# Up products of two expert stages in three fp32r terms, with expert numbers read behind them

**Trace summary.** One profiled execution on the slowest core, in us unless ns is written; L12 is line 12 of the kernel. 1 busy time (PEld: TensorE's weight loads), 2 busy tenths in 40 slices (PEclk: granted clock), 3 DMA queues, 4 the chain that ended last, 5 costly groups with the idle time before them and its releaser, 6 DMA issues.

```text
span 727.5 us, 12637 instructions
## 1 busy us (share of the span) xinstructions
PE 552.2 (76%) x3824; PEld 439.4 (60%) x3825; DVE 419.6 (58%) x1347; ACT 232.4 (32%) x481; POOL 325.3 (45%) x511
## 2 busy tenths in 40 slices
PE   2677776777508999937789999999999761688880
PEld 1455555555306887825587887888779760355550
DVE  3667666877312333156767797988878434243443
ACT  1344554344213334502314324142342111133330
POOL 6222654453551444512242557456574656054451
PEclk9888888678558999958999999999999985699995
DMA  1662446500011122010000001000004000122216
GB/s 38 269 193 85 143 152 256 217 18 16 16 41 44 52 64 65 26 44 15 15 1 16 1 17 30 2 15 7 7 15 175 16 15 29 34 64 62 68 36 173
DMA packets 33625, 46.42 MB, mean 64 GB/s; under 512 B 6422, under 2 KB 27805, under 8 KB 30896
## 3 DMA queue, kind: packets, MB, share of 16 engines
q1 hardware_dynamic: 28464, 36.43, 15.2%
q0 software_dynamic: 5120, 9.47, 3.8%
HBM read 22.62 MB, written 24.36 MB: 65 GB/s over the span
## 4 chain that ended last, share of the span: by engine, by line
PE 39%; DVE 20%; issue 17%; POOL 12%; DMA 5%; ACT 4%; SPq 1%; POOLq 1%; DVEq 0%; ACTq 0%
PE ps L1813 6%; PE ps L1140 5%; PE ps L1645 4%; DVE o L1411 3%; DVE mx L836 3%; PE ps L986 3%; POOL xe L655 3%; PE ps L1828 2%; POOL y_lo L1267 2%; PE ps L1581 2%; DMA emb<-in_embed,ids_s 2%; PE ps L1570 2%; PE ps L1650 2%; PE ps L1130 2%; DMA xe<-xe 2%
## 5 line engine op out<-in xcount | busy, mean ns | idle before, releaser
L655 POOL DMA_INDIRECT xe<-xs,slot_u x64 | 64.8, 1013 | 21.1 <-issue 17.5
L1645 PE MATMUL ps<-y_hi,w_hi 128*128 128x256 f32 x256 | 66.0, 295 | 6.0 <-ACT y_hi L1531 5.9
L1267 POOL TENSOR_TENSOR y_lo<-yT,y_hi 128x512 fp32r<-128x512 f32 x32 | 41.7, 1315 | 60.9 <-ACT y_hi L1531 60.7
L1692 POOL DMA_INDIRECT y<-yo,dst_u x40 | 38.8, 971 | 57.4 <-DVE dst_u L1754 51.0
L1225 POOL DMA_INDIRECT y<-ye,dst_u x40 | 39.1, 977 | 53.7 <-DVE dst_u L1206 42.6
L1645 PE MATMUL ps<-y_hi,w_lo 128*128 128x256 f32 x256 | 62.9, 283 | 0.0
L1531 ACT ACTIVATE y_hi<-yT 128x512 fp32r<-128x512 f32 x32 | 20.2, 631 | 119.3 <-DVE yT L1440 119.3
L1645 PEld LDWEIGHTS ps<-y_hi,w_hi 128*128 128x128 f32 x256 | 49.2, 192 | 8.6 <-ACT y_hi L1531 5.5
L986 PE MATMUL ps<-xT,w_rep 128*128 128x256 f32 x128 | 45.0, 511 | 12.2 <-DVE xT L807 11.6
L928 ACT ACTIVATE hi_t<-ps,bias_lo,lo_rows 128x256 fp32r<-128x256 f32 x64 | 31.9, 561 | 64.5 <-PE ps L986 64.4
L1168 ACT ACTIVATE hT<-ps,b_p 128x320 f32<-128x320 f32 x64 | 33.7, 527 | 58.2 <-PE ps L1130 57.6
(11 more groups left out here) (248 smaller groups left out, 1335.9 us busy)
## 6 DMA issues: line engine op xcount, KB each, us to landing
xe<-zeros SPq DMA_DIRECT2D x10, 1024.0 KB, 3.9
xe<-xe SPq DMA_DIRECT2D x8, 325.0 KB, 3.0
xt<-xe SPq DMA_DIRECT2D x40, 65.0 KB, 1.8
y<-zeros SPq DMA_DIRECT2D x2, 1024.0 KB, 3.9
w1e<-in_w1e SPq DMA_DIRECT2D x2, 1024.0 KB, 5.0
w2e<-in_w2e SPq DMA_DIRECT2D x2, 1024.0 KB, 5.2
w<-in_w SPq DMA_DIRECT2D x2, 1024.0 KB, 6.1
yy<-y SPq DMA_DIRECT2D x16, 128.0 KB, 2.2
```

What stands on the lines that cost most here:

```text
L655: pool.indirect_dma_start(out=rows, out_offset=bass.IndirectOffsetOnAxis(ap=slot_u[:, p, s, k:k + 1], axis=0), in_=xs[:, p, s, k], in_offs ...
L1267: pool.tensor_tensor(y_lo[:, 2 * m:2 * m + 2], yT[:, 2 * m:2 * m + 2], y_hi[:, 2 * m:2 * m + 2].bitcast(F32), ALU.subtract).then_inc(*QC_P ...
L1645: pe.matmul(ps[:, 3 + n, 0:L], w[:, hd, n * P:(n + 1) * P], y_hi[:, hd], start=(hd == 0 and w is not w1_lo), stop=False)
```

**Timings so far.**

- median of 3 runs: 733.41 us
- profiled execution, its own time: 729.34 us
- profiled execution, span: 727.5 us
- TensorE busy: 552.2 us, 76%
- VectorE busy: 419.6 us, 58%
- GpSimd busy: 325.3 us, 45%
- ScalarE busy: 232.4 us, 32%
- mean granted TensorE clock: 0.87
- share of the chain that ended last: TensorE, VectorE, issue, GpSimd: 39%, 20%, 17%, 12%

**Computes.**

```python
h = tok(x, embed)                                    # [8, 256, 128]
h = h + softmax_attention(layernorm(h))              # layer 0
h = h + moe0(layernorm(h))
h = h + linear_attention(layernorm(h))               # layer 1, with a 1024 -> 512 -> 128 feature MLP
h = h + moe1(layernorm(h))

# moe0: 8 experts, top 2, capacity 640 slots per expert
hid = gelu(einsum('ecd,edf->ecf', expert_in, W1) + b1)     # d 128, f 512
out = einsum('ecf,efd->ecd', hid, W2) + b2                 # weighted and summed per token
# moe1: 8 experts, top 2, no capacity
y = (silu(x @ w_gate[e]) * (x @ w_up[e])) @ w_down[e]      # hidden 256
```

**Change tried.** Both expert stages compute the up product x w as three fp32r products, x_hi w_hi + x_hi w_lo + x_lo w_hi, in place of one fp32 product. The first layer splits an expert's weights on VectorE and its tokens on ScalarE (high) and VectorE (low). The second layer's weights are loaded at the start of its attention and split there, one expert per batch, on ScalarE and GpSimd. The expert numbers are read behind the up products, into one of two register sets. The first layer's token rows have their index and weight columns copied aside, so that the next load into the buffer waits for the token turn only.

```diff
 # first layer: loads, TensorE, ScalarE, VectorE
-                sp.wait_ge(*EX_DD.at(e - 2, "weighted b"))
+                sp.wait_ge(*EX_TD.at(e - 2, "xT tail"))
...
-                pe.wait_ge(*EX_TD.at(e, "xT tail"))
-                pe.wait_ge(*EX_W.at(e, "b1"))
+                pe.wait_ge(*EX_TD.at(e, "lo"))
+                pe.wait_ge(*EX_W.at(e, "w1 lo"))
...
-                    pe.matmul(ps[:, 2 + n % 4, 0:HALF], w1_p[:, p, f * P:(f + 1) * P],
-                              xeT[:, p, half * HALF:(half + 1) * HALF], start=True, stop=True)\
+                    pe.matmul(out, w_hi, xe_hi[:, p, cols], start=True, stop=False)
+                    pe.matmul(out, w_lo, xe_hi[:, p, cols], start=False, stop=False)
+                    pe.matmul(out, w_hi, xe_lo[:, p, cols], start=False, stop=True)\
...
+            def high(e, p, u):
+                act.wait_ge(*EX_TD.at(e, "xT tail"))
+                act.activation(xe_hi[:, p], xeT[:], ACT.Identity).then_inc(*EX_TA.step("hi"))
...
-            skewed(act, [(up, 1)], E)
+            skewed(act, [(up, 1), (high, 0)], E)
...
-                dve.tensor_copy(w1_p[:, p:p + 1], w1e[:, bass.ds(e, 1)]).then_inc(*EX_W.step("w1"))
+                dve.tensor_copy(w1e_hi[:, p:p + 1], w1e[:, bass.ds(e, 1)]).then_inc(*EX_W.step("w1 hi"))
...
+                dve.tensor_tensor(w1e_lo[:, p:p + 1], w1e[:, bass.ds(e, 1)], w1e_hi[:, p:p + 1].bitcast(F32),
+                                  ALU.subtract).then_inc(*EX_W.step("w1 lo"))
...
+                dve.tensor_copy(xe_meta[:, p], xe[:, p, :, D:]).then_inc(*EX_TD.step("meta"))
...
+                dve.wait_ge(*EX_TA.at(e, "hi"))
+                dve.tensor_tensor(xe_lo[:, p], xeT[:], xe_hi[:, p].bitcast(F32), ALU.subtract)\
+                   .then_inc(*EX_TD.step("lo"))
 # second layer's attention: loads, GpSimd, ScalarE
+            sp.dma_start(wgu[:, 0:E // 2], a["wgu"][:, 0:E // 2]).then_inc(ld_wgu, 16)
+            sp.dma_start(wgu[:, E // 2:], a["wgu"][:, E // 2:]).then_inc(ld_wgu, 16)
...
-            sp.wait_ge(*QB_PE.at(B - 1, "s1"))
-            sp.dma_start(wgu[:, 0:E // 2], a["wgu"][:, 0:E // 2]).then_inc(ld_wf, 16)
-            sp.dma_start(wgu[:, E // 2:], a["wgu"][:, E // 2:]).then_inc(ld_wf, 16)
...
+            def split(b, p, u):
+                e = bass.ds(b, 1)
+                pool.wait_ge(*WG_ACT.at(b, "hi"))
+                pool.tensor_tensor(wgu_lo[:, e], wgu[:, e], wgu_hi[:, e].bitcast(F32), ALU.subtract)\
+                    .then_inc(*WG_POOL.step("lo"))
...
-            skewed(pool, [(masks, 1), (rows_of, 4), (first_norm, 0), (low((0, 1)), 2), (norm_outputs, 1),
+            skewed(pool, [(masks, 1), (rows_of, 4), (first_norm, 0), (split, 2), (low((0, 1)), 2), (norm_outputs, 1),
...
+            def split(b, p, u):
+                if isinstance(b, int) and b == 0:
+                    act.wait_ge(ld_wgu, N_WGU)
+                act.activation(wgu_hi[:, bass.ds(b, 1)], wgu[:, bass.ds(b, 1)], ACT.Identity)\
+                   .then_inc(*WG_ACT.step("hi"))
...
-            skewed(act, [(scores(0), 1), (values(1), 1), (scores(1), 1), (high((0, 1)), 2), (high((2,)), 2),
+            skewed(act, [(scores(0), 1), (values(1), 1), (scores(1), 1), (split, 2), (high((0, 1)), 2), (high((2,)), 2),
 # second layer's experts: VectorE, ScalarE, TensorE
-                dve.tensor_copy(xtT[:].rearrange("p i t -> p (i t)"), ps[:, 0, 0:2 * P])\
-                   .then_inc(*FT_DVE.step("xT"))
+                dve.wait_ge(*FT_ACT.at(t, "hi"))
+                dve.tensor_tensor(xt_lo[:].rearrange("p i t -> p (i t)"), ps[:, 0, 0:2 * P],
+                                  xt_hi[:].rearrange("p i t -> p (i t)").bitcast(F32), ALU.subtract)\
+                   .then_inc(*FT_DVE.step("lo"))
...
-            skewed(dve, [(hidden(0), 1), (turn, 0), (hidden(1), 1), (down, 2)], NPAIR, peeled=2)
+            skewed(dve, [(hidden(0), 1), (hidden(1), 1), (turn, 0), (down, 2)], NPAIR, peeled=2)
...
-            skewed(act, [(hidden, 1), (turn, 1)], NPAIR)
+            def high(t, p, u):
+                act.wait_ge(*FT_PE.at(t, "xT"))
+                act.activation(xt_hi[:].rearrange("p i t -> p (i t)"), ps[:, 0, 0:2 * P], ACT.Identity)\
+                   .then_inc(*FT_ACT.step("hi"))
+
+            skewed(act, [(hidden, 1), (high, 0), (turn, 1)], NPAIR)
...
+            sets = [[pe.alloc_register(f"expert{n}_{i}") for i in range(6)] for n in range(2)]
...
-                pe.load(regs, tab_e[0:1, bass.ds(first, 3), :].rearrange("p t i -> p (t i)"))
+                if p == 0:
+                    pe.load(sets[looks[0] % 2], tab_e[0:1, bass.ds(t + 2, 3), :].rearrange("p t i -> p (t i)"))
+                    looks[0] += 1
...
-                    pe.matmul(ps[:, 1 + i], xtT[:, i],
-                              wgu[:, bass.ds(experts["up"][p][i], 1)].rearrange("p e f -> p (e f)"),
-                              start=True, stop=True).then_inc(*FU_PE.step(f"gu{i}"))
+                    e = bass.ds(expert(0, 2 - p, i), 1)
+                    w_hi, w_lo = (w[:, e].rearrange("p e f -> p (e f)") for w in (wgu_hi, wgu_lo))
+                    pe.matmul(ps[:, 1 + i], xt_hi[:, i], w_hi, start=True, stop=False)
+                    pe.matmul(ps[:, 1 + i], xt_hi[:, i], w_lo, start=False, stop=False)
+                    pe.matmul(ps[:, 1 + i], xt_lo[:, i], w_hi, start=False, stop=True)\
+                      .then_inc(*FU_PE.step(f"gu{i}"))
...
-            skewed(pe, [(look, 1), (up, 1), (turn, 0), (down, 2), (turn_hidden, 1)], NPAIR, unroll=2)
+            skewed(pe, [(up, 1), (look, 1), (turn, 0), (down, 2), (turn_hidden, 1)], NPAIR, unroll=2)
```

More of the change, by code:

```diff
@@ L251, in lm_tower @@
         mask = sb("mask", [P, L + P])
-        wgu = sb("wgu", [P, E, 2 * HE])
+        with ExitStack() as whole:
+            wgu = whole.enter_context(nc.sbuf_tensor("wgu", [P, E, 2 * HE], F32))
+        wgu_lo = sb("wgu_lo", [P, E, 2 * HE], F32R)
         s_T = sb("s_T", [P, H1, L + P])
@@ L310, in lm_tower @@
         attention0.close()
-        w1_p = sb_layer0("w1_p", [P, 2, F0])
+        w1e_hi = sb_layer0("w1e_hi", [P, 2, F0], F32R)
+        w1e_lo = sb_layer0("w1e_lo", [P, 2, F0], F32R)
         b1_p = sb_layer0("b1_p", [P, 2, FT])
-        xeT = sb_layer0("xeT", [P, 2, CAP])
+        xe_meta = sb_layer0("xe_meta", [P, 2, CT, 2])
+        xeT = sb_layer0("xeT", [P, CAP])
+        xe_hi = sb_layer0("xe_hi", [P, 2, CAP], F32R)
+        xe_lo = sb_layer0("xe_lo", [P, 2, CAP], F32R)
         hT = sb_layer0("hT", [P, 2, FT, CAP])
@@ L353, in lm_tower @@
         att = sb1("att", [P, ST, D])
+        wgu_hi = sb1("wgu_hi", [P, E, 2 * HE], F32R)
         attention1.close()
         xt = sb("xt", [P, 2, 2, XW])
-        xtT = sb("xtT", [P, 2, P])
+        xt_hi = sb("xt_hi", [P, 2, P], F32R)
+        xt_lo = sb("xt_lo", [P, 2, P], F32R)
         meta = sb("meta", [P, TILES2, 2])
@@ L405, in lm_tower @@
         scattered_y1 = [sem("scattered_y1_0"), sem("scattered_y1_1")]
-        EX_W = steps("ex_w", ["w1", "b1"])
+        EX_W = steps("ex_w", ["w1 hi", "b1", "w1 lo"])
         EX_T = steps("ex_t", ["xT", "xT tail"])
@@ L409, in lm_tower @@
         EX_D = steps("ex_d", ["down a", "down b"])
-        EX_TD = steps("ex_td", ["xT", "xT tail"])
+        EX_TD = steps("ex_td", ["meta", "xT", "xT tail", "lo"])
+        EX_TA = steps("ex_ta", ["hi"])
         EX_UA = steps("ex_ua", [f"gelu{u}" for u in range(2 * FT)])
@@ L421, in lm_tower @@
         ld_wf = sem("ld_wf")
+        ld_wgu = sem("ld_wgu")
+        WG_ACT = steps("wg_act", ["hi"])
+        WG_POOL = steps("wg_pool", ["lo"])
         b1_ready = sem("b1_ready")
@@ L455, in lm_tower @@
         FT_PE = steps("ft_pe", ["xT"])
-        FT_DVE = steps("ft_dve", ["xT", "meta"])
+        FT_DVE = steps("ft_dve", ["lo", "meta"])
+        FT_ACT = steps("ft_act", ["hi"])
         FU_PE = steps("fu_pe", ["gu0", "gu1"])
@@ L527, in _ @@
         def _(pool):
-            for s in (PG_POOL, PA_POOL, PR_POOL, PF_POOL, EX_POOL, QA_POOL, QB_POOL, QC_POOL, QR_POOL, QF_POOL):
+            for s in (PG_POOL, PA_POOL, PR_POOL, PF_POOL, EX_POOL, QA_POOL, QB_POOL, QC_POOL, QR_POOL, QF_POOL,
+                      WG_POOL):
                 s.start(pool)
@@ L608, in _ @@
         def _(act):
-            for s in (PA_ACT, PB_ACT, PR_ACT, EX_UA, QA_ACT, QB_ACT, QC_ACT, QR_ACT, FU_ACT, FH_ACT):
+            for s in (PA_ACT, PB_ACT, PR_ACT, EX_UA, EX_TA, QA_ACT, QB_ACT, QC_ACT, QR_ACT, FU_ACT,
+                      FH_ACT, FT_ACT, WG_ACT):
                 s.start(act)
@@ L1124, in up @@
             def up(e, p, u):
-                pe.wait_ge(*EX_TD.at(e, "xT tail"))
-                pe.wait_ge(*EX_W.at(e, "b1"))
+                pe.wait_ge(*EX_TD.at(e, "lo"))
+                pe.wait_ge(*EX_W.at(e, "w1 lo"))
                 for n in range(2 * FT):
-                    f, half = n // 2, n % 2
+                    f, cols = n // 2, slice(n % 2 * HALF, (n % 2 + 1) * HALF)
```

(66 more changed lines are left out.)

**After the run.** Faster: a run takes 3.3% less time than it did.

The changed kernel takes 706.05 us (median of 4 runs, 704.76 to 716.66), beside 732.2 us for the kernel before (median of 4 runs), timed on the same chip. The ratio is 0.9667, with a 95% interval of 0.9623 to 0.9711: faster by 3.3%. It is a ratio of fast runs and leaves out the one of 716.66 us, which was slow, at a lower granted clock than the other three. The profiled execution has a span of 703.4 us, 24.1 us under the span before.

The account below looks back on a forecast made before the run. The prediction took TensorE to set the pace of the second layer's expert stage. Its terms, 9.3 + 5 + 1.3 - 4 = 11.6 us faster, gave 721.8 us, range 710 to 733 us.

Parts of the forecast that it names:

- the read of the expert numbers: Second layer's expert stage: ten reads of 0.96 us issue time, 9.6 us, about half hidden beside the up products, gaining 5 us.
- the fear that a read behind the up products delays the token turn and the down products: Second layer's expert stage: whatever of the read outlasts the up products delays ready token turns and down products; no separate size.
- The fp32r terms in the second layer's experts: Second layer's up products: six fp32r products take 1.40 us instead of 1.865, over 20 pairs a gain of 9.3 us.
- The first layer's experts: First layer's expert stage: earlier token turn gains 2.8 us, less about 1.5 us for rounding and subtraction; net 1.3 us.
- The later start: First layer's expert stage: rounding and subtraction ahead of the first up product cost about 1.5 us.
- the one that had eight gelus of 4.29 us set an expert's pace: First layer's expert stage: down products wait for the last of eight gelus, 4.29 us, so faster up products gain little.
- the turn that no longer waits for its load: First layer's expert stage: the turn, which waited 0.19 us, fits before the last gelu; about 0.35 us per expert, 2.8 us.
- The split in the attention: Second layer's attention: eight GpSimd subtractions of 1.3 us mostly fit into idle time; three of eight charged, costing 4 us.
- The rival: GpSimd sets every attention round, its eight subtractions lengthen the chain, the read hides nothing: 743.6 us; slower by over 0.5%, chance 0.11.

**Why the direction was right and the size was not.**

The prediction had the time fall by 11.6 us to 721.8 us, within 710 to 733 us. It fell by 3.3% to 706.05 us, outside the range. The direction was right; three of its four terms were mis-sized, all to the slow side, and the fourth by up to 2 us to the fast side.

**Main cause: the read of the expert numbers stood on TensorE's path and now runs under the up products.** The prediction priced it at ten times 0.96 us and took half as hidden, 5 us. Moving the read alone, into two register sets and with every product as before, shortened the second expert stage from 91.43 to 78.41 us: 13.0 us. Two parts of the step failed. The price was read from one issue piece of 0.96 us, while the chain had pieces up to 1.47 us, 10.97 us together; a further 0.22 us in each of nine up products that followed a read (1.98 in place of 1.76 us); and, behind the first piece of 1.13 us, a pair's round with 3 us at half of TensorE's clock (granted 0.50), 5.19 us in place of 3.43 us. And the fear that a read behind the up products delays the token turn and the down products was unfounded: in the steady part of the changed kernel's stage the chain has no issue piece of 0.1 us or more, and ahead of the read stand 1.4 us of queued products. Putting it ahead again in the changed kernel brought pieces of 0.47 to 0.68 us back and lengthened the stage by 6.9 us. Part of the 13.0 us was not the place: with the read still ahead, but two register sets, each number copied only where it is used, and no read ahead of the second pair, the stage of the kernel before fell by 4.1 us, 2.9 of them that pair's piece and its slow round. The place itself is worth the other 8.9 us.

**The fp32r terms in the second layer's experts, forecast at 9.3 us, gave 7.3 to 9.3 us.** The forecast of 6 x 0.234 us per pair was close (1.41 to 1.48 us in most pairs of the trace). With the read already behind the products, the terms took the stage from 78.41 to 71.09 us, 7.3 us; with the read ahead and two register sets in both, from 87.29 to 77.97 us, 9.3 us, 1.4 us of it in shorter issue pieces. The mean of 1.865 us that the prediction subtracted from held part of the read's price, the 1.98 us behind each read; from 1.76 us its own sum would have been 20 x 0.36 = 7.2 us. Read and terms make the 20.3 us of this stage together: 13.0 + 7.3.

**The first layer's experts, forecast at 1.3 us, gave 3.8 us.** The later start was forecast well: the rounding and subtraction of the first tokens put the first up product back by 1.8 us (221.32 to 223.10 us), where the prediction had 1.5. The step that failed is the one that had eight gelus of 4.29 us set an expert's pace. 4.29 us was TensorE's pace, shown on ScalarE's row: a gelu takes 0.53 us, but the next starts before it has ended, and once the products came faster the eight took 3.61 us. With the products put back in fp32, and the loads of the changed kernel kept, they took 4.29 us again and the stage lost 4.7 us. So the products' gain passed through, and the period fell from about 9.8 to 9.1 us. The Trainium skill's page "ScalarE: Activation LUTs", section "What ACT_TABLE_LOAD costs", says that ACTIVATEs back to back overlap by about 93 ns. The trace agrees: (8 x 0.528 - 3.61) / 7 = 0.088 us, at the pace at which TensorE delivers. The prediction's own gain for this stage, the turn that no longer waits for its load, did not show: with fp32 products and loads two ahead the stage took 83.26 us, beside 82.43 us before.

**The split in the attention, charged with 4 us, cost nothing that shows.** From the end of the first expert stage to the first token load of the second, the kernels took 318.21 and 318.32 us; the steady part of the attention, where six of the eight splits stand, took 202.9 and 202.8 us. The reason was in the prediction, GpSimd's idle time ahead of its subtractions; the charge for three of eight was not needed. That idle time fell from 60.9 to 49.3 us, and to 41.0 us with each new subtraction made twice, while the steady part grew by 0.4 us.

**The rival**, in which GpSimd sets every attention round and the read hides nothing, so that the kernel gets slower, did not occur in either half.

Sum by the traces: 13.0 + 7.3 + 3.8 = 24.1 us, the whole difference of the spans. The attention and the two ends differ by 0.1 us each and cancel.

**What to carry to other kernels.**

A read into an engine's registers can stand on the path where the work queued ahead of it is short; put it behind the longest run of queued products, and price it by all issue pieces of the chain plus what the work behind them takes longer, not by one piece. An engine's busy time on a row of several instructions can be the pace of the engine that feeds it: divide what one takes by how far apart they start before calling it the limit. New work for an engine can go in at no cost that shows where it stands just ahead of a long wait of that engine.

**What the runs showed of the hardware that was not expected.**

Gelus of 128x320 that take 0.528 us each ran eight in 3.61 us: starts 0.44 us apart where TensorE delivers every 0.44 us.

The granted clock moved parts that the change leaves alone by more than some effects under test. At the head of the second layer's attention TensorE is idle for over 10 us in both kernels and is granted half its clock, 1.2 GHz, when it starts again. In the 10 us that begin 20 us after that head it was granted 0.66 of the full 2.4 GHz on average in the kernel before and 0.83 in the changed one, and the head took 2.3 us longer at the lower figure (101.35 beside 99.07 us up to a later batch's key products). 64 small products between the expert stage and the attention took 8.88 us in the kernel before and 11.36 us in the changed one, where the granted clock of that stretch was 0.79 and 0.53; this took back what the attention's head gave. Such parts have to be cut off before stages are compared.

In the second expert stage of the kernel before, the clock fell once more: TensorE stood idle for 0.57 us and, after 0.44 us of work, for 1.13 us at the first exposed read, and a microsecond after it took up work again it was granted 0.50, from 631 to 634 us. Behind the later pieces of 0.96 to 1.47 us, which stand between longer rounds, it kept the full clock (1.00 from 640 to 700 us).
